# The first image's projection moved into the last attention head, whose denominators TensorE sums alone; positions placed amid the next residual; padding issued on two queues

### Which function is being tuned?

```python
# attention layer, per image: vals is softmax(q k^T / sqrt(d)) v, heads side by side
vals = jnp.einsum('bnhm,bmhd->bnhd', attn, v).reshape(B, N, C)
out = vals @ w_proj + b_proj
t = t + attention_layer(_ln_t(t))          # the residual

# routed layer on layer-normed tokens
xt = _ln_t(t).reshape(-1, d)
route_prob = softmax(xt @ Wr + br)
routes = argmax(route_prob)                # one expert for each token
y = gelu(xt @ W1[e] + b1[e]) @ W2[e] + b2[e]   # taken where routes == e
```

### What was edited?

In the last head (no head left behind it) GpSimd adds nothing, and TensorE sums all eight blocks with products with ones. TensorE also turns the first image's values to channels inside that head, ScalarE copies them out between its exponentials, and TensorE projects them after its last sums, the outputs of the last head between the two halves; the two PSUM pairs that hold the results are kept for the output stage. There VectorE's residual is split into its two adds, the statistics and the scale, and the positions of the image before stand between the second add and its statistics; TensorE's count moves ahead of the first turn of the normed rows, and the turn of the next image's values waits for each half's add by itself. In the expert stage ScalarE's queue takes half of the padding and the first weights. The diff, without the lines that only declare or hand on buffers and semaphores:

```diff
--- before.py
+++ after.py
@@ -830,11 +830,10 @@
...
-        vals_t = keep["vals_t"]
+        vals_t, vals_c, w_pr = keep["vals_t"], keep["vals_c"], keep["w_pr"]
...
-        ps_m = ps("ps_m", [P, 2, HALF])
-        ps_e = [ps(f"ps_e{k}", [P, 2, HALF]) for k in range(2)]
+        ps_m, ps_e = keep["ps_v0"], [keep["ps_v1"], ps("ps_e1", [P, 2, HALF])]
@@ -909,6 +908,9 @@
                 pool.dma_start(io["t_scr"][B * N:B * N + P, :], padding[:, 0:C]).then_inc(sems["zeroed"], 16)
                 def head(t, j, first=False, left=SLOTS):
+                    if not left:
+                        return
                     h, total = SLOTS * t + j, added[j % 2]
                     for m in range(1, ADDED):
                         pool.wait_ge(a_exp, NB * h + m + 1)
@@ -946,6 +948,13 @@
                             hd.row_hi(act, ps_o[j % 2], t, j + 1)
                         if m == 3 and not first:
                             outputs(t, j - 1)
+                        if m in (4, NB - 1) and not left:
+                            values_in(m // 5)
+                def values_in(i):
+                    act.wait_ge(sems["pe_vt"], i + 1)
+                    nc.scalar.activation(vals_c[:, i, :], flat(ps_m), ACT.Copy).then_inc(sems["a_vt"], 1)
                 stream(act, head)
                 outputs(HEADS // SLOTS - 1, SLOTS - 1)
@@ -991,6 +1000,25 @@
                         values(j, m)
                     for m in range(ADDED, NB):
                         sums(j, expd[:, m, :], pe_pv)
+                def last_tail(j):
+                    for m in range(ADDED, NB):
+                        values(j, m)
+                    for m in range(ADDED, NB):
+                        sums(j, expd[:, m, :], pe_sum if m == NB - 1 else pe_pv, last=(m == NB - 1))
+                def turn_vals(i):
+                    pe.wait_ge(*((sems["a_vt"], i) if i else (hd.v_max, 2 * NB * HEADS)))
+                    turn(nc, ps_m, lambda j: vals_t[:, i, j, :], ident).then_inc(sems["pe_vt"], 1)
+                def project(q):
+                    if q == 0:
+                        pe.wait_ge(sems["consts_in"], 16 * OUTPUT_CONSTS)
+                        pe.wait_ge(sems["a_vt"], CT)
+                    by_token(nc, (ps_m, ps_e[0])[q], vals_c, w_pr, q).then_inc(sems["pe_pr"], 1)
                 def all_sums(t, j):
                     pe.wait_ge(g_add, (ADDED - 1) * (SLOTS * t + j + 1))
@@ -1017,6 +1045,8 @@
                             hd.maxima(pe, ps_m, NB * h + LEAD + i, (j + ahead) % SLOTS, (i + LEAD) % NB)
                     for c in range(NB // 2):
+                        if c in (1, 3) and not left:
+                            turn_vals(c // 2)
                         step_maxima(2 * c)
                         step_scores(2 * c)
                         step_scores(2 * c + 1)
@@ -1039,15 +1069,19 @@
                                     pe.wait_ge(hd.v_mrow, h + 2)
                             for m in (2 * c - 2, 2 * c - 1):
                                 values(j, m)
+                            if not left:
+                                for m in (2 * c - 2, 2 * c - 1):
+                                    sums(j, expd[:, m, :], pe_pv)
                             if c == 1 and not first:
                                 all_sums(t, j - 1)
                 stream(pe, head)
                 pe.wait_ge(a_exp, NB * HEADS)
-                tail(SLOTS - 1)
-                all_sums(HEADS // SLOTS - 1, SLOTS - 1)
+                last_tail(SLOTS - 1)
+                project(0)
                 outputs(HEADS // SLOTS - 1, SLOTS - 1)
+                project(1)
             @block.vector
             def _(dve):
@@ -1111,22 +1145,23 @@
@@ -1189,9 +1224,8 @@
                         act.wait_ge(pe_rtt, b)
                     nc.scalar.activation(lg[:, :], ps_r[:, 0:QUARTER], ACT.Copy).then_inc(a_rt, 1)
-                for b in range(2):
-                    for t in range(CT):
-                        values(b, t)
+                for t in range(CT):
+                    values(1, t)
                 for b in range(B):
                     normed(b)
                     for half in range(2):
@@ -1207,9 +1241,9 @@
                 pe.wait_ge(consts_in, all_consts)
                 def turn_vals(b, t):
-                    if b and t == 0:
-                        pe.wait_ge(v_res1, 2 * b)
+                    pe.wait_ge(v_res1, CT * (b - 1) + t + 1)
                     turn(nc, ps_v[t], lambda j: vals_t[:, CT * b + t, j, :], ident).then_inc(pe_vt, 1)
                 def project(b, q):
@@ -1256,20 +1290,16 @@
                     last.then_inc(pe_count, 1)
                 for t in range(CT):
-                    turn_vals(0, t)
-                project(0, 0)
-                project(0, 1)
-                for t in range(CT):
                     turn_vals(1, t)
                 for b in range(B):
                     if b + 1 < B:
                         project(b + 1, 0)
+                    if b:
+                        count(b - 1)
                     turn_norm(b, 0)
                     if b + 1 < B:
                         project(b + 1, 1)
-                    if b:
-                        count(b - 1)
                     turn_norm(b, 1)
                     if b + 2 < B:
                         turn_vals(b + 2, 0)
@@ -1290,17 +1320,22 @@
                 over_e = lambda ap: ap.rearrange("p (t o) -> p t o", o=1).to_broadcast([P, NB, E])
-                def residual(b):
-                    r, k = res[b], b % 2
-                    dve.wait_ge(res_in[b], 16)
-                    for q in range(2):
-                        dve.wait_ge(pe_pr, 2 * b + q + 1)
-                        nc.vector.tensor_tensor(r[:, 4 * q:4 * q + 4, :], flat(ps_v[q]).rearrange("p (j c) -> p j c", c=C),
-                                                r[:, 4 * q:4 * q + 4, :], ALU.add).then_inc(v_res1, 1)
-                        dve.wait_ge(v_res1, 2 * b + q + 1)
-                        for j in range(4 * q, 4 * q + 4):
-                            st.did(nc.vector.bn_stats(bst[:, j, :], r[:, j, :]))
+                def residual(b, q):
+                    if q == 0:
+                        dve.wait_ge(res_in[b], 16)
+                    dve.wait_ge(pe_pr, 2 * b + q + 1)
+                    half = res[b][:, 4 * q:4 * q + 4, :]
+                    nc.vector.tensor_tensor(half, flat(ps_v[q]).rearrange("p (j c) -> p j c", c=C), half, ALU.add).then_inc(v_res1, 1)
+                    dve.wait_ge(v_res1, 2 * b + q + 1)
+                def statistics(b, q):
+                    for j in range(4 * q, 4 * q + 4):
+                        st.did(nc.vector.bn_stats(bst[:, j, :], res[b][:, j, :]))
+                def scale(b):
+                    k = b % 2
                     moments(nc, st, mv, bst, pause)
                     st.wait()
                     step(nc.vector.tensor_scalar(var[:, :], mv[:, :, 1], LN_EPS, None, ALU.add))
@@ -1338,12 +1373,20 @@
                     nc.vector.tensor_copy(pos[:, first:first + NB], pos_f[:, :]).then_inc(sems["v_pos"], 1)
                     dve.wait_ge(sems["v_pos"], b + 1)
-                residual(0)
+                for q in range(2):
+                    residual(0, q)
+                    statistics(0, q)
+                scale(0)
                 for b in range(B):
                     if b + 1 < B:
-                        residual(b + 1)
+                        residual(b + 1, 0)
+                        statistics(b + 1, 0)
+                        residual(b + 1, 1)
                     if b:
                         positions(b - 1)
+                    if b + 1 < B:
+                        statistics(b + 1, 1)
+                        scale(b + 1)
                     router(b)
                 positions(B - 1)
@@ -1409,18 +1452,18 @@
...
+        def pad_rows(eng, experts):
+            eng.wait_ge(v_pad, 1)
+            for e in experts:
+                row = eng.value_load(pad_pos[0:1, e:e + 1], min_val=0, max_val=E * REGION - P)
+                eng.dma_start(io["xs_scr"][bass.ds(row, P), :], keep["padding"][:, :]).then_inc(padded, 16)
         with nc.Block() as block:
             @block.sync
             def _(sp):
-                sp.wait_ge(v_pad, 1)
-                for e in range(E):
-                    row = sp.value_load(pad_pos[0:1, e:e + 1], min_val=0, max_val=E * REGION - P)
-                    sp.dma_start(io["xs_scr"][bass.ds(row, P), :], keep["padding"][:, :]).then_inc(padded, 16)
-                sp.wait_ge(scattered, 16 * (TB - NB))
-                sp.wait_ge(v_experts, 1)
+                pad_rows(sp, range(0, E // 2))
                 def load(i):
@@ -1440,11 +1483,11 @@
                     sp.wait_ge(g_taken, i)
                     load(i)
-                weights(0, 0, first=True)
                 sp.wait_ge(padded, 16 * E)
                 sp.wait_ge(last_scattered, 16 * NB)
                 sp.wait_ge(v_start, 1)
                 load(0)
```

(23 more changed lines are left out.)

### What did one profiled run look like?

One profiled execution on the slowest core, in us unless ns is written; L12 is line 12 of the kernel. 1 busy time (PEld: TensorE's weight loads), 2 busy tenths in 40 slices (PEclk: granted clock), 3 DMA queues, 4 the chain that ended last, 5 costly groups with the idle time before them and its releaser, 6 DMA issues. The chain is left out here.

```text
span 1258.1 us, 23090 instructions
## 1 busy us (share of the span) xinstructions
PE 1140.3 (91%) x7436; PEld 810.9 (64%) x7437; DVE 665.8 (53%) x1481; ACT 423.9 (34%) x501; POOL 584.0 (46%) x570
## 2 busy tenths in 40 slices
PE   6899999896779999999999999988825999999995
PEld 3677676675345555555555555546615999999994
DVE  4264545445447777777777777714741333333331
ACT  1312131210125555555555555553520111111110
POOL 0003030302027888877877888880262444444443
PEclk8999999797679999999999999998956999999998
DMA  6204361222251323323232323133426555656651
GB/s 206 59 1 126 134 184 67 111 84 106 101 164 37 97 79 94 88 63 92 59 92 59 97 71 103 32 119 106 162 102 183 195 190 206 201 190 208 199 189 62
DMA packets 61606, 148.41 MB, mean 118 GB/s; under 512 B 11360, under 2 KB 31776, under 8 KB 59904
## 3 DMA queue, kind: packets, MB, share of 16 engines
q1 hardware_dynamic: 54032, 124.96, 31.0%
q0 software_dynamic: 7536, 22.96, 5.6%
HBM read 104.58 MB, written 39.87 MB: 115 GB/s over the span
## 5 line engine op out<-in xcount | busy, mean ns | idle before, releaser
L217 DVE TENSOR_REDUCE s_nmax<-h_ps_m 128x1 f32<-128x512 f32 x484 | 311.3, 685 | 116.4 <-PE h_ps_m L211 106.5
L921 POOL TENSOR_TENSOR h_added<-h_added,h_expd 128x1024 f32<-128x1024 f32 x128 | 304.8, 2381 | 39.2 <-ACT h_expd L944 30.9
L944 ACT ACTIVATE h_expd<-h_ps_e 128x1024 f32<-128x1024 f32 x256 | 248.2, 1021 | 155.2 <-PE h_ps_e L963 150.6
L1626 PEld LDWEIGHTS ps_h<-xs_c,lnt 128*128 128x128 f32 x1248 | 148.2, 195 | 4.8 <-issue 2.9
L1626 PE MATMUL ps_h<-xs_c,lnt 128*128 128x128 f32 x1248 | 148.7, 278 | 2.3 <-DVE xs_c L1578 2.3
L1636 PE MATMUL ps_y<-w,vals_t 128*128 x624 | 141.2, 379 | 0.6 <-DVE ys L1591 0.6
L418 POOL TENSOR_TENSOR a_res<-a_res,a_lnt 128x2048 f32<-128x2048 f32 x4 | 18.2, 4538 | 262.1 <-DVE a_lnt L123 262.1
L977 PE MATMUL h_ps_o<-h_expd,s_vh 128*32 128x256 f32 x2048 | 137.9, 387 | 0.6 <-ACT h_expd L944 0.6
L1667 ACT ACTIVATE vals_t<-ps_h 128x1024 f32<-128x1024 f32 x39 | 40.0, 1024 | 261.4 <-DVE ps_h L1571 261.4
L1636 PEld LDWEIGHTS ps_y<-w,vals_t 128*128 128x128 f32 x624 | 115.5, 190 | 15.1 <-issue 1.0
L580 PE MATMUL a_ps_v<-a_val,a_expd 128*128 128x257 f32 x512 | 119.8, 387 | 5.1 <-ACT a_expd L458 4.5
(11 more groups left out here) (198 smaller groups left out, 1461.2 us busy)
## 6 DMA issues: line engine op xcount, KB each, us to landing
lnt<-in_w SPq DMA_DIRECT2D x39, 1024.0 KB, 4.9
qk_scr<-a_head_hi SPq DMA_DIRECT2D x16, 512.0 KB, 2.6
qk_scr<-a_head_lo SPq DMA_DIRECT2D x16, 512.0 KB, 3.6
w<-in_w SPq DMA_DIRECT2D x8, 1024.0 KB, 5.4
xs<-xs_scr SPq DMA_DIRECT2D x39, 128.5 KB, 2.1
a_x_t<-in_x_t POOLq DMA_DIRECT2D x4, 1024.0 KB, 9.3
r_scr<-a_res POOLq DMA_DIRECT2D x4, 1024.0 KB, 5.9
v_scr<-res SPq DMA_DIRECT2D x4, 1024.0 KB, 3.9
```

Source lines behind the costliest of these rows:

```text
L217: self.nc.vector.tensor_reduce(self.nmax[k][:, nb, half:half + 1], ps_m[:, half, :], AX.X, ALU.max, negate=True).then_inc(self.v_max, 1)
L921: nc.gpsimd.tensor_tensor(total[:, :], (expd[:, 0, :] if m == 1 else total[:, :]), expd[:, m, :], ALU.add).then_inc(g_add, 1)
L944: nc.scalar.activation(expd[:, m, :], flat(ps_e[m % 2]), ACT.Exp, scale=SCALE).then_inc(a_exp, 1)
L1626: last = nc.tensor.matmul(ps_h[k][:, c // 4, c % 4 * P:(c % 4 + 1) * P], w1_now[k][:, t, c * P:(c + 1) * P], xs_c[:, t, :], start=(t == 0) ...
```

### How long did it take before?

| | |
|---|---|
| time, median of 3 runs | 1255.8 us (1254.9 to 1257.5) |
| the profiled execution: its time, its span | 1260.13 us, 1258.1 us |
| TensorE busy | 1140.3 us, 91% of the span |
| VectorE busy | 665.8 us, 53% |
| ScalarE busy | 423.9 us, 34% |
| GpSimd busy | 584.0 us, 46% |
| first tile of the experts, TensorE starts | 955.26 us |

### Faster or slower?

The edit hardly moved the run time (-0.36%).

The kernel with the change took 1251.5 us (median of 5, 1251.0 to 1255.7) where the kernel before took 1255.8: a ratio of 0.9964, with a 95% interval from 0.9952 to 0.9976. That is 4.3 us, not the 10 that were forecast. The profiled execution has a span of 1249.6 us, 8.5 us under that of before (1258.1): the two traces differ by twice what the medians do.

The account below looks back on a forecast made before the run. The prediction took a chain over TensorE, GpSimd and VectorE to bound the kernel; scatters moving 10 us earlier, plus 0 to 1 us from padding and weights, made about -10 us: 1246.0 us, likely 1242.5 to 1251.0.

Parts of the forecast that it names:

- Projection and sums in the last head: Last head to output stage: the first image's second add starts near 858.7 instead of 865.30, so 6.6 us are gained.
- The added sums: TensorE in the last head: 24 more sums cost 3.2 us, as 8 took 1.08; its sums end near 847.5.
- Positions amid the next residual: Output stage: the second image's positions start at 901 for 911.09; their place gives 4.65 us, less about 1.3.
- VectorE's last positions: End of the output stage: they ended at 927.6, gain only some 3 us, end level with GpSimd and cap the gain.
- Padding and first weights: Expert stage: they were not what ended last before the experts; splitting them brings 0 to 1 us.

Follow-up runs that it names:

- before, second trace: The kernel before, run again with no edit for a second trace: 1258.4 us, ratio 0.9990 (0.9978 to 1.0002).
- change, second: The changed kernel, run again with no edit for a second trace: 1254.1 us, ratio 0.9950 (0.9933 to 0.9967) to the kernel before.

### Why the time fell by 4 us and not by 10

**Main cause.** The kernel became faster because TensorE sums, turns and projects inside the last head instead of behind GpSimd's adds (28.2 us from that head's scores to the end of the first image's second add, for 33.7), and because positions set ahead of statistics start the second image's scatters 3.2 us earlier still. It gained 4.3 us and not the forecast 10 because the first weights' load, moved ahead of the last scatter, made the wait for that scatter 2.2 us longer, because the forecast was reckoned from a trace in which the old stretch of 33.7 us had taken 36.3, and because the half clock moved on to the second image's projection (0 to 1.5 us in the traces of the change). About 1 us of it is left open. From rows of two traces of each kernel, us from mark to mark (adds to their ends; positions(1) are the second image's):

| | before, first trace | before, second trace | change, first | change, second |
|---|---|---|---|---|
| span start to last head's scores | 830.2 | 829.0 | 830.3 | 830.8 |
| to the first image's second add | 36.3 | 33.7 | 28.2 | 28.2 |
| to the second image's second add | 12.7 | 12.7 | 14.2 | 12.7 |
| to the end of positions(1) | 34.4 | 34.4 | 31.2 | 31.2 |
| to the last scatter's issue | 33.1 | 32.9 | 33.1 | 33.1 |
| to the first tokens turned | 8.6 | 8.0 | 10.0 | 10.5 |
| to the end | 302.9 | 301.8 | 302.5 | 302.1 |

**Projection and sums in the last head: the mechanism held, the size was off.** The forecast had the first image's second add start 28.5 us behind the last head's scores (830.2 to 858.7); all five traces with this part show 27.0. It had this start 6.6 us earlier than in the first trace of before (35.1 us); against the two other traces without this part (32.5 us) the gain is 5.5. That the two figures lie so near is in part luck: the new stretch was forecast 1.5 us too long, the old one was taken 2.6 us too long. In the first trace of before TensorE waited 4.05 us for GpSimd, and then ran the sums and the first 4 us of the projection at half clock (granted clock 0.50 to 860 us): the projection took 9.34 us. In the second trace it waited as long, and the projection took 7.17. One trace gave one draw of the clock.

The added sums were priced right by two errors that cancel. The forecast took 3.2 us for 24 more sums, at the 1.08 us that eight took. Each sum of the program stands as two in the rows, so 48 were added there, and the 1.08 us is a price at half clock (two other traces have 0.64). The change shows them as three rows of 16 at 1.05 us each, 3.15 us. The forecast's own terms also add up to sums that end at 848.3, not at the 847.5 that it named; they ended at 846.8. From the last head's scores to there TensorE was busy for 16.4 us where it had been for 12.4: the added sums and turns cost 4.0 us and not the 5.2 reckoned, since rows that follow each other overlap, and 0.56 us of it filled a stand.

**What the clock gave back.** With this part TensorE is busy through the first projection at full clock (1.00 from 845 to 855 us in the first trace of the change), and stands later, while VectorE adds the first image and ScalarE copies; then the granted clock is 0.50 (860 to 865 us). The first half of the second image's projection, 3.72 us before, took 5.44, 5.16, 5.51 and 5.44 in four traces of kernels with this part and 3.72 in one, where the granted clock stayed at 1.00. From the first image's second add to the second image's it is 12.7 us without this part, 12.7 to 14.2 in the change, and 15.9 with the part alone, where TensorE's next turn waits for both adds and ran at half clock too. With the part alone the kernel was faster by a ratio of 0.9974 (0.9957 to 0.9991), 3.3 us. "TensorE: Matmul & The Clock Gate" in the Trainium skill (What's actually happening) says that the clock follows how busy TensorE has lately been, and that the look at it runs freely, not from the kernel's start. The traces agree: the same code's projection took 9.34 us in one execution and 7.17 in another.

**Positions amid the next residual: right.** The forecast had the second image's positions begin right behind the fourth image's second add and not behind that image's statistics as well: 4.65 us, less 1.3 for which TensorE would be held, 3.35 in all. From the end of the second image's second add to that of positions(1) it is 34.4 us in three traces with the old place and 31.2 in four with the new one, so 3.2. In a fifth with the new place (the change with the load held back) it is 32.9, as the clock fell during the fourth image's projection (0.78 from 900 to 905 us). No run has the new place alone; its worth is read from these rows. As forecast, VectorE's last positions moved less than the scatters (927.60 to 924.79) and ended level with them, 0.4 us behind.

**Padding and first weights: wrong in sign.** This is the step that failed: the forecast said that padding and first weights were not what ended last before the experts, so that splitting them over two queues would bring 0 to 1 us. They weren't on the path, but they are counted on the same 16 DMA engines as the scatter that is. On ScalarE's queue the 1 MB of weights is issued ahead of the last scatter and not behind it. In three traces with the early load (two of the change, one of the change without the last head's part) the wait behind the last scatter's issue was 6.77, 6.99 and 7.45 us; in five with the load behind it 4.42, 4.78, 4.92, 4.93 and 5.52: 2.2 us by the means. The 4.78 is the change with that one load held back and its padding still on two queues, so the load is the cause and the padding is not. The early load itself landed in 10.1 us, and in 6.1 when held back on the same queue; nothing waited for it, as the first tile waited for its tokens. "DMA: Bandwidth & Descriptors" in the Trainium skill (Queues, rings and completion order) says that each engine takes turns between the queues that have work for it, packet by packet. The trace agrees, as load and scatter both took longer. In times, the change with the load held back had a ratio of 0.9941 (0.9920 to 0.9961), and with the whole expert stage put back 0.9939 (0.9919 to 0.9959), beside 0.9964 and 0.9950 (0.9933 to 0.9967) for the change itself. These intervals touch; the 2.2 us are shown by the traces.

**The sum.** 5.5 and 3.2 us were gained where the forecast had 6.6 and 3.35. The early load gave back 1.9 by the time that TensorE had the first tokens (10.1 us behind the last scatter's issue by the mean of three traces, 8.2 of the other five), where the forecast had a gain of 0 to 1. The second image gave back 0 to 1.5. That leaves 5.3 to 6.8 us; the change measured 4.3 us on one chip and 0.9950, 6.3 us, on another. The parts add up as well: the last head's part alone 0.9974, the change without it 0.9988 (0.9974 to 1.0002), together 0.9962.

**Still open.** The last head began at 829.2 to 833.0 us in five traces with the last head's part (mean 830.9) and at 829.0 to 830.3 in three without it (829.8). This 1 us may be chance. Four of the five had two more drops of the clock in the convolution stage, near 104 and 179 us (granted clock 0.83 over 10 us), and none of the three had them, though that stage's code is the same; why was not found. The rival that these drops cost the change 4 us fell: the stage ended some 3.5 us later in all five (its last projection starts at 294.7 to 295.8 us, for 291.3 to 292.5), but most was made up before the heads; with the last head's part alone, which had them, the last head began at 829.2, and the one trace without them (the change with the load held back) began it latest, at 833.0.

### What carries over to other kernels?

Before a gain is reckoned from one trace, look at the granted clock of the stretch that the change removes: a price taken at half clock is worth less in another execution (36.3 us here for 33.7), and a stretch that is made denser can pass its half clock on to the work behind it (5.44 us for 3.72). A large load that nothing waits for was better issued behind the small transfer that everything waited for: moving it "out of the way" to an idle queue moved it ahead, and the small transfer's landing took 2.2 us longer. And a trace's span is compared with the median only after the profiled execution's own time was set beside it (1260.1 against 1255.8 here).

### What did the hardware show?

A 1 MB load in flight on another queue lengthened the wait for the last of eight scatters of 128 rows from 4.9 to 7.1 us (means of five and three traces), and took 10.1 us itself; issued behind that scatter on the same queue, it landed in 6.1. Two executions of the same kernel differed by 2.6 us in one 34 us stretch, 2.2 of it in one projection, whose first 4 us ran at a granted clock of 0.50 in one and 1.00 in the other.
